# Expert layer: first routed expert split in pieces, three weight slots, and a new order of the small work

## The edit

- The second expert's weights (the first routed expert) are split in seven pieces: high parts on ScalarE behind the products 9 to 15 of `dense(0)`, low parts on VectorE one product later. GpSimd has no part in this expert.
- Three weight slots instead of two. The `h` parts of the shared experts lie in the third slot, and the routed tiles have `h` parts of their own. The slot table counts modulo three.
- The transposes of tokens 768 and up have turns of their own (products 2, 3, 7, 8, 12), and the first turns come ahead of the weight parts.
- The router weights are split once, in the attention, and handed on; the attention ends with one Silu.
- TensorE loads the slot of the next tile behind the first chunk of a tile and the expert of the next tile behind the second chunk.
- In `dense(1)` one tile is combined behind each of the products 4 to 19, the last low part of `h` comes ahead of the additions of the unit before, and the output is stored two tiles at a time instead of four.

```diff
+            act.wait_ge(ssT_ready, NB)
+            act.activation(ss[:, 0:1], bq_sb[:, 0:1], ACT.Silu).then_inc(silu_tried, 1)
...
-    SLOTS = 2
+    SLOTS = 3
+    TURN = {2: TPG + LATE, 3: TPG + LATE + 2, 7: 2 * TPG + LATE, 8: 2 * TPG + LATE + 2, 12: 3 * TPG + LATE}
...
+        PIECES = IT + 2
+        FIRST_PIECE = 2 * IT - 1
...
-            for g in range(NG):
-                sp.wait_ge(out_added, NT + (g + 1) * TPG)
-                sp.wait_ge(combined, TOP * (g + 1) * TPG)
-                ts = slice(g * TPG, (g + 1) * TPG)
-                sp.dma_start(out_t[:, ts, :], xres[:, ts, :]).then_inc(stored, 16)
+            for g in range(0, NT, 2):
+                sp.wait_ge(out_added, NT + g + 2)
+                sp.dma_start(out_t[:, g:g + 2, :], xres[:, g:g + 2, :]).then_inc(stored, 16)
...
-            w_low(1)
             pool.wait_ge(cleared, 16)
...
-                if j == 2:
+                if j <= SLOTS:
                     pool.wait_ge(out_ready, UNITS * TPG)
...
-                    if d == 0 and k == 4:
-                        w_high(1)
+                    if d == 0 and k in TURN:
+                        xT_high(TURN[k])
+                        xT_high(TURN[k] + 1)
+                    if d == 0 and 0 <= k - FIRST_PIECE < PIECES:
+                        next_high(k - FIRST_PIECE)
...
+            def next_low(n):
+                dve.wait_ge(next_hi_done, n + 1)
+                dve.tensor_tensor(piece(wgu_lo[:, 1], wd_lo[:, 1], n), piece(wgu_raw, wd_raw, n),
+                                  piece(wgu_hi[:, 1], wd_hi[:, 1], n).bitcast(F32), ALU.subtract).then_inc(next_split, 1)
...
-            dve.wait_ge(wr_loaded, 16)
-            dve.tensor_copy(wr_hi[:], wr[:]).then_inc(wr_done, 1)
-            dve.wait_ge(wr_done, 1)
-            dve.tensor_tensor(wr_lo[:], wr[:].rearrange("p (k e) -> p k e", k=KK),
-                              wr_hi[:].bitcast(F32), ALU.subtract).then_inc(wr_done, 1)
...
+                        if d == 0 and 0 <= k - 1 - FIRST_PIECE < PIECES:
+                            next_low(k - 1 - FIRST_PIECE)
...
+                        if d == 1 and k >= HT - NT:
+                            combine(k - HT + NT)
+                    if u == UNITS - 1:
+                        to_lo(HT - 1)
                     if u > 0:
                         add(u - 1)
...
-                    if d == 1 and u > 0:
-                        combine(u - 1)
-                to_lo(HT - 1)
-                if d == 1:
-                    combine(UNITS - 1)
-                    dve.wait_ge(combined, TOP * NT)
                 add(UNITS - 1)
...
             for t in range(TILES + 1):
                 if t < TILES:
-                    at[t] = slot(t)
                     expert_ready(t)
                     chunk(t, 0, at[t])
+                if t + 1 < TILES:
+                    at[t + 1] = slot(t + 1)
                 if t >= 1:
                     hT(t - 1)
                 if t < TILES:
-                    for c in range(1, NCH):
+                    chunk(t, 1, at[t])
+                if t + 1 < TILES:
+                    of[t + 1] = expert(t + 1)
+                if t < TILES:
+                    for c in range(2, NCH):
                         chunk(t, c, at[t])
```

More of the change, by code:

```diff
@@ L872, in mamba_phase, with cross_attention_phase @@
         mamba_scan(nc, xres, ident, kept, first, retired, next_weights)
-def cross_attention_phase(nc, xres, ident, raw, xn_ffn, logits, wq_loaded, next_weights, router_w, ctx_T, mask, wq, bq, wk, bk, wv, bv, wo, qn, kn):
+def cross_attention_phase(nc, xres, ident, raw, xn_ffn, logits, wr_parts, wq_loaded, next_weights, router_w, ctx_T, mask, wq, bq, wk, bk, wv, bv, wo, qn, kn):
     D = P
@@ L915, in cross_attention_phase @@
         wr = sb("wr", [P, KK, E])
-        wr_hi = sb("wr_hi", [P, KK, E], F32R)
-        wr_lo = sb("wr_lo", [P, KK, E], F32R)
+        wr_hi, wr_lo = wr_parts
         st2 = sb("st2", [P, TB, 6])
@@ L975, in cross_attention_phase @@
                              "f_lo_done", "logits_ready", "logits_done"))
+        silu_tried = sem("silu_tried")
         def slot(b, h):
@@ L1503, in expert_parts, with ffn_phase @@
             raw[:, n:n + width // P * HID].rearrange("p (i c) -> p i c", c=HID))
-def ffn_phase(nc, xres, ident, raw, xn, score, weights_loaded, router_w, w_gate_up, w_down, out):
-    E = router_w.shape[1] // KK
+def ffn_phase(nc, xres, ident, raw, xn, score, wr_parts, weights_loaded, w_gate_up, w_down, out):
+    wr_hi, wr_lo = wr_parts
+    E = wr_hi.shape[-1]
     E_ALL = w_down.shape[0]
@@ L1518, in ffn_phase @@
     NCH = len(CH)
-    SLOTS = 2
+    SLOTS = 3
+    PART = 2 * KK * I
+    WIDE = 2 * (PART + IT * HID)
     XR = 4
@@ L1541, in ffn_phase @@
         xT_lo = sb("xT_lo", [P, KK, TOK], F32R)
-        wr = sb("wr", [P, KK * E])
-        wr_hi = sb("wr_hi", [P, KK, E], F32R)
-        wr_lo = sb("wr_lo", [P, KK, E], F32R)
         earlier = sb("earlier", [P, E, E])
@@ L1560, in ffn_phase @@
         wgu_raw, wd_raw = expert_parts(raw, I)
[L1561 to L1564, removed]
+        room = sb("room", [P, SLOTS * WIDE + 4 * I], F32R)
+        parts = room[:, 0:SLOTS * WIDE].rearrange("p (s w) -> p s w", s=SLOTS)
+        wgu_hi, wgu_lo = (parts[:, :, n * PART:(n + 1) * PART].rearrange("p s (g k i) -> p s g k i", g=2, k=KK)
+                          for n in range(2))
+        wd_hi, wd_lo = (parts[:, :, 2 * PART + n * IT * HID:2 * PART + (n + 1) * IT * HID]
+                        .rearrange("p s (i c) -> p s i c", i=IT) for n in range(2))
         silu = sb("silu", [P, 2, I])
         h = sb("h", [P, 2, I])
-        h_hi = [sb(f"h_hi{b}", [P, IT, TG], F32R) for b in range(2)]
-        h_lo = [sb(f"h_lo{b}", [P, IT, TG], F32R) for b in range(2)]
+        h_room = [room[:, (SLOTS - 1) * WIDE + n * IT * TG:(SLOTS - 1) * WIDE + (n + 1) * IT * TG] for n in range(4)]
+        h_hi, h_lo = ([w.rearrange("p (i t) -> p i t", i=IT) for w in h_room[2 * n:2 * n + 2]] for n in range(2))
+        t_room = [room[:, SLOTS * WIDE + n * I:SLOTS * WIDE + (n + 1) * I] for n in range(4)]
+        th_hi, th_lo = ([w.rearrange("p (i t) -> p i t", i=IT) for w in t_room[2 * n:2 * n + 2]] for n in range(2))
         xg = sb("xg", [P, XR, HID])
@@ L1583, in ffn_phase @@
         ps_logit = ps_hT[:, 0:LATE * E].rearrange("p (t e) -> p t e", t=LATE)
-        wr_loaded, cleared, scattered, stored = (
-            sem(n) for n in ("wr_loaded", "cleared", "scattered", "stored"))
+        cleared, scattered, stored = (sem(n) for n in ("cleared", "scattered", "stored"))
         xg_loaded, y_stored = ([sem(f"{n}{u}") for u in range(XR)] for n in ("xg_loaded", "y_stored"))
         gathered = [sem(f"gathered{g}") for g in range(NG)]
-        (ln_stats, ln_aggr, ln_veps, ln_rstd, normed, xT_ready, xT_hi_done, xT_lo_done, wr_done, consts_done) = (
+        (ln_stats, ln_aggr, ln_veps, ln_rstd, normed, xT_ready, xT_hi_done, xT_lo_done, consts_done) = (
             sem(n) for n in ("ln_stats", "ln_aggr", "ln_veps", "ln_rstd", "normed", "xT_ready", "xT_hi_done",
-                             "xT_lo_done", "wr_done", "consts_done"))
+                             "xT_lo_done", "consts_done"))
         (logits_ready, score_step, score_exp, route_step, chosen_done, count_ready, place_ready, table_done) = (
@@ L1597, in ffn_phase @@
         part_hi_done, part_split, counts_in = sem("part_hi_done"), sem("part_split"), sem("counts_in")
+        next_hi_done, next_split = sem("next_hi_done"), sem("next_split")
         (gate_ready, up_ready, silu_done, h_done, h_hi_done, h_lo_done, out_ready, out_added) = (
@@ L1604, in ffn_phase, with piece @@
                              "hT_ready", "hT_hi_done", "hT_lo_done", "tiles_done", "y_done", "combined"))
-        def tiles_of_h(b, t):
-            return b[t % 2][:, :, 0:P]
+        PIECES = IT + 2
+        FIRST_PIECE = 2 * IT - 1
+        def piece(gate_up, down, n):
+            if n < IT:
+                return gate_up[:, :, :, n * P:(n + 1) * P]
+            return down[:, 0:3, :] if n == IT else down[:, 3:IT, :]
         block = ctx.enter_context(nc.Block())
@@ L1612, in _ @@
         def _(sp):
-            sp.dma_start(wr[:, :], router_w).then_inc(wr_loaded, 16)
             sp.wait_ge(consts_done, 1)
@@ L1632, in _ @@
             out_t = out.rearrange("b (n p) c -> p (b n) c", p=P)
-            for g in range(NG):
-                sp.wait_ge(out_added, NT + (g + 1) * TPG)
-                sp.wait_ge(combined, TOP * (g + 1) * TPG)
-                ts = slice(g * TPG, (g + 1) * TPG)
-                sp.dma_start(out_t[:, ts, :], xres[:, ts, :]).then_inc(stored, 16)
-            sp.wait_ge(stored, 16 * NG)
+            for g in range(0, NT, 2):
+                sp.wait_ge(out_added, NT + g + 2)
+                sp.dma_start(out_t[:, g:g + 2, :], xres[:, g:g + 2, :]).then_inc(stored, 16)
+            sp.wait_ge(stored, 16 * (NT // 2))
         @block.gpsimd
@@ L1652, in _ @@
```

(100 more changed lines are left out.)

## The program it belongs to

```
logits = einsum('th,eh->te', xt, w_router)              # 8 routed experts
scores = sigmoid(logits)
topk_w, topk_i = top_k(scores, 2)
topk_w = topk_w / sum(topk_w)
gate = silu(einsum('th,eih->tei', xt, wg))              # width 640
up = einsum('th,eih->tei', xt, wu)
expert_out = einsum('tei,ehi->teh', gate * up, wd)
out = einsum('te,teh->th', comb, expert_out)            # comb holds topk_w
sgate = silu(einsum('th,jih->tji', xt, sg))             # 2 shared experts
sup = einsum('th,jih->tji', xt, su)
out = out + einsum('tji,jhi->th', sgate * sup, sd)
```

## The kernel as it stood

| what | us |
|---|---|
| median of 3 runs (1853.18 to 1855.74) | 1853.33 |
| profiled execution, its own time | 1855.66 |
| its span | 1853.9 |
| `dense(0)`, 1358.5 to 1478.5: TensorE busy, mean granted clock | 99.96 of 120.00, 0.90 |
| routed tiles and after, 1478.5 to 1745: TensorE busy, clock | 239.39 of 266.50, 0.97 |
| 1745 to 1840: TensorE busy, clock | 87.67 of 95.00, 0.99 |
| 1840 to the end: TensorE busy, clock | 9.36 of 13.90, 0.83 |
| high part of the router weights on VectorE (L1855), in `dense(0)` | 2.87 |
| table load ahead of the first Silu of `dense(0)` (L1764) on ScalarE | 1.28 |
| eight additions of routed results (L2026) ahead of the last low part | 4.13 |
| one register load of TensorE's sequencer (L2171 or L2174), without what goes with it | 0.30 |
| from one such load (1745.1) to the next (1745.8) | 0.7 |

### Profiler output for the unedited kernel

How to read it: one execution, slowest core, us unless ns; L and a number is a source line. 1 busy time by engine, 2 the same in 40 slices (tenths; PEclk the granted TensorE clock), 3 DMA queues, 4 the chain that set the end, 5 groups by cost and what they waited for, 6 DMA issues and landing times. The chain is left out here.

```text
span 1853.9 us, 29407 instructions
## 1 busy us (share of the span) xinstructions
PE 1658.3 (89%) x10184; PEld 1353.8 (73%) x10184; DVE 1318.7 (71%) x2044; ACT 1207.6 (65%) x2495; POOL 608.3 (33%) x466
## 2 busy tenths in 40 slices
PE   4469999899998999899996999889878899998897
PEld 3347777677776777677774787787767888887787
DVE  5769999899998999899995565555666333332255
ACT  3669999799998999899992654544442133333231
POOL 2213333333333333333333211121115512235551
PEclk9779999999999999999997999999988999999999
DMA  8765444344443444344432000001041322223121
GB/s 306 289 242 207 159 159 159 133 157 167 159 160 132 158 166 160 137 154 164 161 137 91 1 1 1 1 1 43 1 154 43 106 78 83 83 83 119 63 80 57
DMA packets 73535, 220.35 MB, mean 119 GB/s; under 512 B 8881, under 2 KB 28593, under 8 KB 71729
## 3 DMA queue, kind: packets, MB, share of 16 engines
q1 hardware_dynamic: 67728, 192.39, 29.3%
q0 software_dynamic: 5664, 26.09, 4.0%
HBM read 184.63 MB, written 33.82 MB: 118 GB/s over the span
## 5 line engine op out<-in xcount | busy, mean ns | idle before, releaser
L591 POOL TENSOR_TENSOR m_gT<-m_gy,m_zs 128x512 f32<-128x512 f32 x128 | 166.3, 1299 | 557.1 <-DVE m_gy L740 557.1
L699 DVE SCALAR_TENSOR_TENSOR m_xc<-m_ps_x,k_cw,m_xc 128x510 f32<-128x510 f32 (+2 forms) x384 | 285.4, 743 | 17.8 <-ACT m_xc L626 8.7
L823 PE MATMUL m_ps_out<-k_won,m_gT 128*128 128x256 f32 x1024 | 244.4, 382 | 4.4 <-POOL m_gT L591 4.4
L711 DVE TENSOR_TENSOR m_mat<-m_mat,k_cbm 128x768 f32<-128x768 f32 x256 | 232.5, 950 | 2.0 <-ACT m_mat L647 2.0
L823 PEld LDWEIGHTS m_ps_out<-k_won,m_gT 128*128 128x128 f32 x1024 | 194.9, 191 | 37.0 <-POOL m_gT L591 5.3
L811 PE MATMUL m_ps_y<-m_mat,m_xdt 128*64 128x256 f32 (+1 forms) x2048 | 195.4, 333 | 0.0
L647 ACT ACTIVATE m_mat<-m_mat 128x1536 f32<-128x1536 f32 x128 | 188.7, 1474 | 0.1
L811 PEld LDWEIGHTS m_ps_y<-m_mat,m_xdt 128*64 128x64 f32 x2048 | 127.2, 137 | 80.0 <-issue 43.2
L638 ACT ACTIVATE m_mat<-m_a_all,k_cum 128x256 f32<-128x256 f32 x340 | 170.6, 502 | 1.8 <-PE m_ps_y L811 1.8
L2041 DVE TENSOR_TENSOR f_h<-f_silu,f_gu 128x256 f32<-128x256 f32 (+1 forms) x117 | 44.1, 377 | 167.6 <-PE f_ps_hT L2199 121.1
L602 POOL TENSOR_TENSOR m_g_sum<-m_g_sum,m_g_sq 128x512 f32<-128x512 f32 x124 | 161.2, 1300 | 4.5 <-ACT m_g_sq L653 4.3
(11 more groups left out here) (329 smaller groups left out, 4406.3 us busy)
## 6 DMA issues: line engine op xcount, KB each, us to landing
m_wxz<-w_split SPq DMA_DIRECT2D x85, 512.0 KB, 3.4
m_a_all<-a_by_head SPq DMA_DIRECT2D x85, 512.0 KB, 4.3
k_w_first<-w_split SPq DMA_DIRECT2D x43, 512.0 KB, 3.4
k_a_first<-a_by_head SPq DMA_DIRECT2D x43, 512.0 KB, 4.3
w_split<-p_w_hl SPq DMA_DIRECT2D x16, 1024.0 KB, 8.4
raw<-in_w_gate_up POOLq DMA_DIRECT2D x9, 1280.0 KB, 6.1
raw<-in_w_xz SPq DMA_DIRECT2D x16, 512.0 KB, 6.8
raw<-in_w_down POOLq DMA_DIRECT2D x9, 640.0 KB, 8.7
```

What stands on the lines that cost most here:

```text
L591: pool.tensor_tensor(gT[:, n % 2, :], gy[:, n % 2, :], zs[:, n % 2, :], ALU.mult).then_inc(g_done, 1)
L699: dve.scalar_tensor_tensor(out=out[:, :, k:], in0=ps[:, :, 0:SEQ - k], scalar=cw[:, c, TAPS - 1 - k:TAPS - k], in1=out[:, :, k:], op0=ALU. ...
L711: dve.tensor_tensor(mat[:, u, h, :], mat[:, u, h, :], cbm[:, g * BG:(g + 1) * BG, :].rearrange("p b t -> p (b t)"), ALU.mult)\
L823: last = pe.matmul(ps_out[:, q * HID:(q + 1) * HID], gT[:, n % 2, q * P:(q + 1) * P], won[:, c, :], start=c == 0 and q % 2 == 0, stop=c == ...
```

## Expected

TensorE was taken to bound the expert layer, so its idle time and slower clock count. Terms 9.5 + 3.5 + 14.6 + 12 + 8.3 = 48 us, less 2 for collisions: 1853.3 - 46 = 1807 us, likely 1797 to 1823.

## Timing with the edit

Change in run time: -3.0%.

| | before | after |
|---|---|---|
| median of the runs, us | 1853.96 (1853.18 to 1855.74, 4 runs) | 1799.33 (1793.78 to 1800.83, 4 runs) |
| ratio, 95% interval | | 0.9699 (0.9684 to 0.9714) |
| profiled execution, its own time / its span | 1855.66 / 1853.9 | 1793.78 / 1791.8 |
| from the first transpose of the layer to the first product of a tile | 119.6 | 105.6 |
| from there to the first product of `dense(1)` (39 tiles) | 278.7 | 239.8 |

The kernel is 54.6 us faster. The profiled execution of after is the fastest of its four, by 4.7 us; the run with GpSimd held back, further down, shows most of the reason. By the stages of the two traces, dense(0) gave 14.0 us, the tiles 38.9 and the end 10.1, and the layer began 1.0 us later. That makes 62.1 us, 7.5 more than the medians are apart, so the 14.0 us of dense(0) are not what most executions gain.

A forecast was written before the change was run, and what follows sets the result against it.

The forecast's parts named there:

- the stops of TensorE that it named: Expert layer: four touched stops of TensorE, counted by their idle time and the slower clock behind each.
- the term for the register loads: Routed tiles: loads of slot and expert leave TensorE idle 17.2 us in 37 gaps; 12 us saved behind queued work.
- The discount for loads that stay visible: Routed tiles: loads only mostly hidden by queued work, so 12 us of the 17.2 us idle was counted.
- the way to slower that it named: Routed tiles: each load drains TensorE 0.7 us, two per tile, 53 us instead of 17.2; 1857 us; chance of slower 0.02.
- The third weight slot: Routed stage: GpSimd works one expert ahead, removing two stops of 5.8 us; 11.6 us plus 3 of clock.
- The choices of the routing: dense(0): without GpSimd's subtraction TensorE's 7.51 us wait for the choices goes; 7.5 us plus 2 of slow clock.
- the wait for the scattered tokens: dense(0): the scatter starts earlier by as much as the products do, so its wait stays.
- The late logits: dense(0): 3.85 us wait shrinks by router-weight copy and Silu table load; about 2.5 us plus 1 of clock.
- New collisions: GpSimd and VectorE: 2 us taken off the summed gain for new collisions between them.
- The end: End of dense(1): low part first, combining spread; 5.7 us of idle, 2 of clock, 0.6 for the smaller last store.

## Afterwards

### Why the prediction was right

The forecast was 1807 us with a range of 1797 to 1823; 1799.33 us was measured, 54.6 us less than before, and 1796.77 in a second set of runs, 0.2 us below the range. The direction and the stops of TensorE that it named are right. The sum, 46 us less, was 8.6 short all the same: the term for the register loads was put at half of its size, and two smaller terms were put too high and took part of that back. So it is partly luck that the first set of runs lies inside the range, by 2.3 us.

- **The main cause: the register loads of TensorE.** Before each tile TensorE's sequencer loads the tile's weight slot and expert from a table; the change loads them one tile ahead, behind the first two groups of products (chunks) of the tile. With the loads put back ahead of each tile the kernel took 1824.06 us, 25 to 27 more: nearly half of the whole gain. The prediction said that the loads left TensorE idle 17.2 us in 37 gaps and that 12 us of it would be hidden. This is the step that missed. The waits view counts a gap from the recorded end of the last product; between two tiles that was 0.38 us in the kernel before, but start to start it was 0.66 us where the products come every 0.12, and the first product behind the gap held the next one back for another 0.1 (0.33 us instead of 0.23). A tile took 6.74 us (median from first product to first product) and now takes 6.06; of the 38.9 us that the stage gave, 14.2 belong to the two stops of the next point, and 24.7 are left. The discount for loads that stay visible was wrong too: all are hidden, two gaps at the first tiles apart, and with both loads in one place they still are (1797.82 us against 1796.77, a tile at 6.05 us). That rules out the way to slower that it named, in which each of the two loads stops TensorE for its full 0.7 us in every tile.
- **The third weight slot: 14.6 us forecast.** Two tiles waited 5.8 us each for GpSimd's split of the next expert, and the four tiles around these stops together took 14.2 us more than four others. With two slots in the new kernel two waits of 6.3 us came back, the tile stage took 16.0 us more and the kernel 1813.75 us, 14 to 17 more. Right in mechanism and size.
- **The choices of the routing: 9.5 us forecast.** TensorE waited 7.51 us because two small VectorE operations took 5.46 and 2.80 us during GpSimd's subtraction. With the second expert split on GpSimd again they took 5.44 and 2.80 instead of 0.23 each, and dense(0) grew by 6.7 us. Right in mechanism; the size was nearly 3 us too high. The forecast added 2 us of slower clock, and TensorE's busy time in the stage differed by 0.3. It also said that the wait for the scattered tokens stays: without this collision that wait is 1.4 us longer (3.14 against 1.73). Over the whole change it went from 2.8 to 3.1 us, so there the statement held within 0.3.
- **The late logits: 3.5 us forecast.** The forecast took 2.5 us off their wait for the router-weight copy and the table load of Silu, and the wait fell by 1.25, from 3.85 to 2.6 us. This term missed too. In the traces the normalisation of the last tokens now comes later, at 1365.11 us instead of 1362.07 with a layer that began 1.0 us later, which goes against the copy that is gone; no run tests that. dense(0) as a whole fell by 14.0 us in the first pair of profiles: 8.7 less idle time of TensorE and 5.4 less busy time, at a mean granted clock of 0.97 instead of 0.90. The choices explain 6.7 of the 14.0. The remaining 7.3 us were not taken apart by a run, so which part of the change gave them is open. In five of seven profiles 4 us of them are lost again, as follows.
- **New collisions: 2 us were set aside.** One came, and costs about 4 us where it comes: the second normalisation of the last tokens on VectorE and GpSimd's first subtraction start within 0.1 us of each other, and in five of seven profiles the two normalisations take 3.43 us instead of 0.74 and end just behind GpSimd. With GpSimd held back until they are done the kernel took 1792.97 us against 1796.77, and dense(0) 105.7 us against 109.8. Before the change the same subtraction (from 1365.02 us on) lay beside the copy of the router weights (from 1365.12 on), which took 2.87 us for 16 columns. The Trainium skill (SBUF — State Buffer, Who interferes with whom) says that `copy`, `cast` and `tensor_scalar` may take the port pair that VectorE shares with GpSimd, and that the engine that issues first then holds it for its whole instruction while the other is blocked. The traces agree in that each slow operation ended within 0.2 us of GpSimd's own. Which of the two issued first in a near tie they do not show.
- **The end: 8.3 us forecast.** VectorE combined eight results ahead of the last low part, and TensorE waited 5.67 us and then ran at the slower clock. The stage from `dense(1)` to the end fell by 10.1 us: 5.67 of wait, 2.2 of the last product, 0.8 behind it with the smaller last store (4.1 us from the last product to the end before, 3.3 after), and 1.5 elsewhere in the stage. With the old order alone put back the wait was 5.87 us, the last product took 9.42 us instead of 7.2, and the kernel took 1803.77 us; with its base on another chip that is 4 to 7 us more by the medians. Right in mechanism, and near in size.

### What to carry to other kernels

A small gap in front of every tile of a loop is worth more than the idle column says: take it from start to start and compare it with the spacing of neighbouring products, then multiply. Register loads that a tile needs belong behind work that keeps the array busy for longer than they take, one step ahead of their use. Before giving GpSimd a long operation, see which copies, casts and `tensor_scalar` operations of VectorE fall beside it on the path: here an operation of 0.23 us took 5.44, until GpSimd's own was done.

### What the runs showed of the hardware

- TensorE's sequencer ran ahead of the array by 0.8 us in front of a tile, where products come every 0.12 us (kernel with the loads put back: load at 1724.3 us; fifteen products from 1723.45 on, the last of them 14 x 0.12 later, at 1725.13), and by 1.3 us behind a chunk, where they come every 0.23 (kernel after: load at 1688.5, last product of the chunk at 1689.83). From one load to the next it is 0.6 to 0.7 us. The two loads together left a gap at every tile in front of it, and behind a chunk one of 0.2 us in 39 tiles.
- The collision of VectorE and GpSimd is decided by less than the records tell apart: the second normalisation began 0.07 us ahead of GpSimd's record in both profiles of one kernel, and took 0.41 us in one and 3.10 in the other. Where it took 0.41, GpSimd paid: its subtraction took 4.89 us (4.41 with GpSimd held back) instead of 2.88, with three subtractions of VectorE on SBUF tiles beside it. These took 1.89 us together, and 1.88 where they came behind GpSimd's.
- A stop of TensorE of 1.74 us ahead of the last tile's down product was followed by a granted clock of 1.00 in eight of the nine profiles; in the one with the end put back as before it was 0.60 from 1706 to 1708 us and 0.54 from 1708 to 1710. The same stop does not always cost the same.
